# The second norm's sums taken into the mix, p2's second half turned in 64-row halves, the stores of x1 issued by SyncE

## The diff under test

- The window means, their sums and the deviations of the second norm are formed by `window_sums` for the windows that are complete: two pairs of windows behind slot 21, one behind slot 28, the last behind slot 31. The deviations are taken from the window's own mean; behind the exchange only the difference of window mean and group mean, squared, is added, on 8 columns.
- The last factors come in three pieces (`NORM_PIECES`), the last behind the fourth gate of p2's rest, and GpSimd waits for the pieces that a unit needs.
- The second half of p2 is turned by 64-row transposes into both banks, with three buffers for the copied units instead of two. Its slots use banks 6, 7 and 2, 3, the second norm's small products bank 4. Its first two units are turned behind slots 28 and 29 instead of 30 and 31, and ScalarE copies unit u+2 ahead of the sigmoid of u instead of behind it.
- The stores of x1 are issued by SyncE, among its loads of z2.
- The statistics of z2's chunk 4 move from the first norm to slots 0 to 2, the root behind slot 3, its factors behind slot 5.

```diff
+        p2_out3 = [*aT, Z[:, 3 * NPX:3 * NPX + UNIT * TILE]]
...
+        small_bank, small_bank_2 = 6, 4
...
+        SUMS_AT = {21: (2, 2), MIXSLOTS - 4: (0, 1), MIXSLOTS - 1: (1, 1)}
+        NORM_PIECES = ((0, 1), (1, WB // 2), (WB // 2, WB))
...
+        def norms_of(unit):
+
+            if set_of(unit) == Z13:
+                return len(NORM_PIECES)
+            return 1 if chunk_of(unit) % CHUNKS_SET < CHUNKS_SET // (WB // 2) else 2
...
-                return (2 + 2 * (g % 2)) * BANK, g - 1
+                return ((2, 4) if g < UNITS_SET // 2 else (6, 2))[g % 2] * BANK, g - 1
...
-            return set_of(unit) in (Z13, P3)
+            return set_of(unit) in (Z13, P3) or UNITS_SET // 2 <= unit < UNITS_SET
...
-            return g5_out[unit % 3] if by_halves(unit) else aT[unit % 2]
+            return (p2_out3 if unit < UNITS_SET else g5_out)[unit % 3] if by_halves(unit) else aT[unit % 2]
...
-                for n in range(4, CHUNKS_SET):
-                    load(n)
+                load(GN_STATS)
+                for n, k in enumerate(MIX_ORDER):
+                    if n == 3:
+                        load(GN_STATS + 1)
+                        load(GN_STATS + 2)
+                    if n == 9:
+                        load(GN_STATS + 3)
+                    wb, h0 = k // PER_WB, k % PER_WB * MIX_H
+                    to_cols, to_rows = xr[k][:, 0:CHUNK // 2], xr[k][:, CHUNK // 2:CHUNK]
+                    stored = st_S if k in X_S else st_A if k in X_A else st_Z if k in X_Z else st_B
+                    sp.wait_ge(x1_r, 2 * n + 2)
+                    sp.dma_start(x1_cols[:, (wb * ROWWIN + h0) * C:(wb * ROWWIN + h0 + MIX_H) * C], to_cols).then_inc(stored, 16)
+                    sp.dma_start(view(x1_rows, (h0 // 2 * WB // 2 + wb) * TILE, [[WB // 2 * TILE, MIX_H // 2], [1, TILE]]),
+                                 view(to_rows, 0, [[TILE, MIX_H // 2], [1, TILE]])).then_inc(stored, 16)
...
-                            pool.wait_ge(norm_3 if s == P3 else norm_r, 1)
+                            pool.wait_ge(*((norm_3, 1) if s == P3 else (norm_r, norms_of(unit))))
...
+                def group_mean(x, o, n, b=small_bank):
 
                     pe.wait_ge(gn_in, n)
-                    o = bank[small_bank][:, o:o + WB]
+                    o = bank[b][:, o:o + WB]
...
+                        wait(pe, evac, unit if by_halves(unit - 1) else unit - 1)
...
-                keep_clock(7, 7)
+                keep_clock(4, 7)
...
-                    if MIXSLOTS - 10 <= m < MIXSLOTS - 2:
+                    if MIXSLOTS - 10 <= m < MIXSLOTS - 4:
                         keep_clock(2, 0)
-                    if m >= MIXSLOTS - 2:
-                        turn(half + m - MIXSLOTS + 2)
+                    if MIXSLOTS - 4 <= m < MIXSLOTS - 2:
+                        turn(half + m - MIXSLOTS + 4)
...
-                        pe.wait_ge(x1_r, MIXSLOTS - 1 + u - half)
+                        pe.wait_ge(x1_r, MIXSLOTS - 2 + u - half)
                     project(u)
                     if u == half:
-                        group_mean(gq[:, 0:WB], 3 * WB, 4)
-                    if u == half + 2:
-                        group_mean(gq[:, 0:WB], 4 * WB, 5)
+                        pe.wait_ge(x1_r, MIXSLOTS)
+                        group_mean(gq[:, 0:WB], 3 * WB, 4, small_bank_2)
+                    if u == half + 1:
+                        group_mean(gq[:, 7 * WB:8 * WB], 4 * WB, 5, small_bank_2)
...
-                    elif s == P2:
...
+                        if s == P2:
+                            act.wait_ge(st_Z, 32 * len(X_Z))
+                            act.wait_ge(proj, max(unit - 2, UNITS_SET // 2))
+                        elif s == Z13 and unit % UNITS_SET < 3:
...
-                root(GN_STATS)
...
-                    if part == 1:
-                        stored = st_S if k in X_S else st_A if k in X_A else st_Z if k in X_Z else st_B
-                        act.wait_ge(x1_r, m + 1)
-                        act.dma_start(x1_cols[:, (wb * ROWWIN + h0) * C:(wb * ROWWIN + h0 + MIX_H) * C], to_cols
-                                      ).then_inc(stored, 16)
-                        act.dma_start(view(x1_rows, (h0 // 2 * WB // 2 + wb) * TILE, [[WB // 2 * TILE, MIX_H // 2], [1, TILE]]),
-                                      view(to_rows, 0, [[TILE, MIX_H // 2], [1, TILE]])).then_inc(stored, 16)
+                    if m == 3:
+                        root(GN_STATS)
...
-                    if m >= MIXSLOTS - 2:
-                        copy_turned(half + m - MIXSLOTS + 2)
+                    if MIXSLOTS - 4 <= m < MIXSLOTS - 2:
+                        copy_turned(half + m - MIXSLOTS + 4)
 
                 for u in range(half, UNITS_SET):
+                    copy_turned(u + 2)
                     if u == half + 4:
                         act.wait_ge(gn_var, 2)
                         act.activation(t_a, t_b, ACT.Sqrt).then_inc(gn_root, 1)
                     sigmoid(u)
                     if u < LIN_UNITS:
                         copy_linear(u)
-                    copy_turned(u + 2)
...
-                p_stats(GN_STATS, [0, 1])
...
-                p_stats(GN_STATS, [2])
...
                 dve.wait_ge(gn_root, 1)
...
+                m_mean, m_var = gq[:, 0:WB], gq[:, 6 * WB:7 * WB]
+
+                def window_sums(wb, n):
+
+                    def both(x, at, step, dims):
+                        return view(x, at + wb * step, [[WB // 2 * step, 2], [step, n], *dims])
+
+                    mean_w, sum_w, var_w = (both(x, 0, 1, []) for x in (m_mean, s1, m_var))
+                    mean_h = both(m_mean, 0, 1, [[0, ROWWIN]])
+                    mu_w, t_w = (both(x, 0, ROWWIN, [[1, ROWWIN]]) for x in (mu, t_a))
+                    fill = [[3 * SLOT_H, n * ROWWIN // SLOT_H], [3, 2]]
+                    filled = 3 * ((WB // 2 + wb) * ROWWIN + SLOT_H - 2) + 1
+                    link(dve.tensor_copy(view(m_tuples, filled, fill), view(m_tuples, filled - 3 * 2, fill)))
+                    link(dve.tensor_tensor(mu_w, both(m_tuples, 1, 3 * ROWWIN, [[3, ROWWIN]]),
+                                           both(bias_x, 0, 1, [[0, ROWWIN]]), ALU.add))
+                    link(dve.tensor_reduce(sum_w, mu_w, AXIS.X, ALU.add))
+                    ins = dve.tensor_scalar(mean_w, sum_w, 1.0 / ROWWIN, None, ALU.mult)
+                    if wb == MIX_ORDER[-1] // PER_WB:
+                        ins.then_inc(gn_in, 1)
+                        dve.wait_ge(gn_in, 4)
+                    else:
+                        link(ins)
+                    link(dve.tensor_tensor(t_w, mu_w, mean_h, ALU.subtract))
+                    link(dve.tensor_tensor(t_w, t_w, t_w, ALU.mult))
+                    link(dve.scalar_tensor_tensor(t_w, both(m_tuples, 2, 3 * ROWWIN, [[3, ROWWIN]]), 1.0 / C, t_w,
+                                                  ALU.mult, ALU.add))
+                    link(dve.tensor_reduce(sum_w, t_w, AXIS.X, ALU.add))
+                    link(dve.tensor_scalar(var_w, sum_w, 1.0 / ROWWIN, None, ALU.mult))
+
+                s1 = gq[:, 5 * WB:6 * WB]
                 for m in range(MIXSLOTS):
                     k, part = MIX_ORDER[m // 2], m % 2
+                    if m < 3:
+                        p_stats(GN_STATS, ([0, 1], [2], [3])[m])
...
-                    if m == 1:
+                    if m == 5:
                         p_norm_of(GN_STATS)
                     for n, last in MIX_STATS.items():
                         if last - 4 < m <= last:
                             p_stats(n, [m - last + 3])
                         if m == last + 2:
                             p_norm_of(n)
...
+                    if m in SUMS_AT:
+                        dve.wait_ge(m_bn, m + 1)
+                        dve.wait_ge(st_Z, 32 * len(X_Z))
+                        window_sums(*SUMS_AT[m])
...
-                link(dve.tensor_copy(view(others, 1, others.ap[1:]), view(others, 1 - 3 * 2, others.ap[1:])))
-                link(dve.tensor_tensor(view(mu, 0, of_wb), m_means, view(bias_x, 0, all_h), ALU.add))
-                link(dve.tensor_reduce(s1, view(mu, 0, of_wb), AXIS.X, ALU.add))
-                dve.tensor_scalar(gq[:, 0:WB], s1, 1.0 / ROWWIN, None, ALU.mult).then_inc(gn_in, 1)
+                m_squares = view(m_tuples, 2, of_tuples)
+                q2 = gq[:, 7 * WB:8 * WB]
                 dve.wait_ge(gn_mm, 4)
-                link(dve.tensor_copy(gm, bank[small_bank][:, 3 * WB:4 * WB]))
-                link(dve.tensor_tensor(view(t_a, 0, of_wb), view(mu, 0, of_wb), view(gm, 0, all_h), ALU.subtract))
-                link(dve.tensor_tensor(t_a, t_a, t_a, ALU.mult))
-                link(dve.scalar_tensor_tensor(view(t_a, 0, of_wb), m_squares, 1.0 / C, view(t_a, 0, of_wb),
-                                              ALU.mult, ALU.add))
-                link(dve.tensor_reduce(s1, view(t_a, 0, of_wb), AXIS.X, ALU.add))
```

(59 more changed lines are left out.)

## The program it belongs to

```python
def _gn(v, G=32, eps=1e-05):   # x is (2, 64, 256, 256): over channels, rows and 8 columns
    g = v.reshape(B_, H_, W_, G, C_ // G)
    return ((g - mean(g, (1, 2, 4))) / sqrt(var(g, (1, 2, 4)) + eps)).reshape(v.shape)

# _L0: windows of 4 x 4 pixels, mixed by a 16 x 16 matrix;  _L1, with z1 = x:
a, b_, c = _ln(z1), _ln(z2), _ln(z3)         # over the 64 channels of a pixel
z12 = _lin(a, l1) * sigmoid(_lin(a, g1))
z13 = _lin(a, l2) * sigmoid(_lin(a, g2))
p2 = _lin(b_, l3) * sigmoid(_lin(b_, g3))
p3 = _lin(c, l4) * sigmoid(_lin(c, g4))
z = einsum('bikc,bkjc->bijc', p2, z12) + einsum('bikc,bjkc->bjic', p3, z13)
z = elu(sigmoid(_lin(a, g5)) * _lin(_ln(z), l5))

x = x + _L0(_gn(x))                          # the mix gives this x ("x1")
x = x + _L1(_gn(x))                          # the second norm is the _gn here
```

## Baseline

| | |
|---|---|
| time, median of 3 runs | 464.13 us (462.37 to 467.1) |
| the profiled execution | 464.58 us, its slowest core's span 462.8 us |
| spans of the 8 cores | 452.3 to 462.8 us |
| granted TensorE clock, mean by core | 0.961 to 0.976 |
| busy, share of the span | PE 86%, DVE 81%, POOL 63%, ACT 60% |
| DMA | 94.17 MB, mean 203 GB/s |
| chain that ended last | PE 55%, DVE 10%, ACT 8%, POOL 6%, issue 4%, ACTq 3%, DMA 2% |

### Its profile

The page is one execution under the profiler, slowest core; times in us unless marked ns, Lnnn a source line. Parts: engine busy times, 40 slices in busy tenths (PEclk is TensorE's granted clock), DMA queues, the critical chain, the costliest instruction groups (busy, mean ns, idle before and its releaser), DMA issues.

```text
span 462.8 us, 10445 instructions; the slowest of 8 cores (452.3 to 462.8 us)
## 1 busy us (share of the span) xinstructions
PE 397.0 (86%) x3860; PEld 318.8 (69%) x3860; DVE 373.4 (81%) x940; ACT 278.1 (60%) x579; POOL 289.9 (63%) x247
## 2 busy tenths in 40 slices
PE   0687669996989697989999899999999998997993
PEld 0265458432345576767878689988888888997892
DVE  2989998876989444567776999279999997699795
ACT  0145754564667565677767635487777776234794
POOL 0699793520643737779980049049999990793596
PEclk9999899997999887999999999999999999999998
DMA  7999993399999545566795761055444522804885
GB/s 224 330 344 343 343 334 99 107 219 345 309 255 303 167 121 174 183 203 230 212 290 145 256 231 76 1 183 185 183 185 183 184 93 61 215 1 140 191 282 207
DMA packets 48745, 94.17 MB, mean 203 GB/s; under 512 B 18740, under 2 KB 35510, under 8 KB 41016
## 3 DMA queue, kind: packets, MB, share of 16 engines
q1 hardware_dynamic: 27448, 72.54, 49.3%
q10 hardware_dynamic: 21248, 20.97, 14.5%
HBM read 68.34 MB, written 25.17 MB: 202 GB/s over the span
## 4 chain that ended last, share of the span: by engine, by line
PE 55%; DVE 10%; ACT 8%; POOL 6%; issue 4%; ACTq 3%; DMA 2%; POOLq 0%; DVEq 0%
PE ps L619 17%; PE ps L644 12%; PE ps L634 7%; PE ps L603 6%; DVE arena L959 5%; PE ps L593 5%; PE ps L696 5%; ACTq L872 2%; DMA sg_d<-arena 2%; ACT arena L864 2%; POOL arena L566 2%; ACT arena L861 2%; POOL arena L504 1%; PE ps L762 1%; ACT arena L792 1%
## 5 line engine op out<-in xcount | busy, mean ns | idle before, releaser
L495 POOL TENSOR_TENSOR arena<-arena 128x512 f32<-128x512 f32 x126 | 158.0, 1274 | 126.9 <-DVE arena L977 67.9
L619 PE MATMUL ps<-arena 64*128 64x128 f32 x1536 | 115.2, 290 | 1.7 <-ACT arena L792 0.8
L619 PEld LDWEIGHTS ps<-arena 64*128 64x128 f32 x1536 | 99.2, 194 | 8.4 <-issue 5.9
L800 ACT ACTIVATE arena<-ps 128x512 f32<-128x512 f32 x96 | 57.4, 598 | 49.8 <-PE ps L619 23.9
L792 ACT ACTIVATE arena<-ps 128x512 f32<-128x512 f32 x128 | 76.0, 597 | 4.1 <-PE ps L593 2.3
L1010 DVE TENSOR_TENSOR arena<-arena 128x512 f32<-128x512 f32 x73 | 72.3, 1001 | 0.1
L1025 DVE TENSOR_TENSOR arena<-ps,arena 128x512 f32<-128x512 f32 x76 | 51.6, 682 | 25.1 <-ACT arena L800 25.1
L696 PE MATMUL ps<-arena 128*128 128x512 f32 x128 | 61.5, 622 | 7.5 <-ACT arena L864 7.2
L959 DVE BATCH_NORM_STATS2 arena<-arena 128x6 f32<-128x128 f32 x256 | 53.6, 280 | 11.9 <-DMA arena<-z 11.8
L593 PE MATMUL ps<-arena 128*128 128x128 f32 x256 | 44.6, 303 | 21.0 <-ACT arena L792 19.3
L498 POOL TENSOR_TENSOR arena<-arena 128x512 f32<-128x512 f32 x55 | 59.8, 1087 | 4.3
(11 more groups left out here) (126 smaller groups left out, 478.1 us busy)
## 6 DMA issues: line engine op xcount, KB each, us to landing
arena<-z SPq DMA_DIRECT2D x24, 1024.0 KB, 7.3
arena<-x SPq DMA_DIRECT2D x16, 1024.0 KB, 20.8
x_cols<-arena ACTq DMA_DIRECT2D x16, 512.0 KB, 5.0
x_rows<-arena ACTq DMA_DIRECT2D x16, 512.0 KB, 6.4
arena<-x_cols SPq DMA_DIRECT2D x8, 1024.0 KB, 6.8
arena<-x_rows SPq DMA_DIRECT2D x8, 1024.0 KB, 5.4
sg_d<-arena ACTq DMA_DIRECT2D x16, 256.0 KB, 6.3
arena<-x_cols SPq DMA_DIRECT2D x16, 256.0 KB, 7.0
```

The source lines that it names most:

```text
L495: pool.tensor_tensor(x, x, factor_ap(unit, shift_p, shift_3, shift_x), ALU.add).then_inc(shifted, 1)
L619: ins = pe.matmul(o, x, w, start=True, stop=True)
L800: act.activation(dst, src, ACT.Sigmoid).then_inc(sig, 1)
```

## Measured

The edit cost 0.70% of the run time.

| | before | after |
|---|---|---|
| median of 20 runs | 463.68 us (460.93 to 467.64) | 467.16 us (465.09 to 476.68) |
| ratio to before, 95% interval | | 1.0070 (1.0042 to 1.0097) |
| profiled: spans of the 8 cores | 452.3 to 462.8 us | 458.4 to 463.9 us |

The changed kernel is slower by 0.7%, about 3.2 us. The forecast was 6 us the other way. Some runs of any of these kernels are longer because cores of one die get a lower clock (in the run of 476.68 us two cores had 0.90); the ratios leave the clearly slow ones out.

A forecast was written before the change was run, and what follows sets the result against it. VectorE was taken to bound the mix, with a serial norm behind it; 5.2 + 1.0 + 1.5 - 1.0 = 6.7 us less, against 0 to 1.5 us given back by the mix, so about 6 us: 458 us, between 452 and 465.

The forecast's parts named there:

- The added work was to fill the holes and the mix to end between 1 us earlier and 2 us later: In the mix: about 10 us more VectorE work fills idle holes (about 9.5 us); the mix gives back 0 to 1.5 us.
- ScalarE's DMA issues of 4.61 and 3.05 us: In the mix: part of VectorE's about 9.5 idle us came from ScalarE sitting in these issues, which the change hands to SyncE.
- The statistics of z2's chunk 4, moved out of the first norm into the mix: In the mix: estimated 4 us of added VectorE work, taken from the stretch ahead of the mix.
- 5.2 us less between the mix and the variance: Behind the mix: VectorE keeps about 1.2 of 3.1 us and 0.6 of some 3.9 us of deviations, so 5.2 us less.
- ScalarE's order may take 1 us back: Second norm: ScalarE's order still puts the root behind four units, which may cost 1 us of the gain.
- A part of the reciprocals held back, 1 us less: Second norm, behind the root: part of the last reciprocals is held back, saving 1 us on the serial path.
- 1.5 us from the 64-row transposes: p2's second half: turned units take 0.47 instead of 0.70 us of TensorE, 1.5 us over 12 to 16 back-to-back units.
- The adverse case of the forecast: Added sums wait on each other, mix ends 8 us later, turning banks tie TensorE to ScalarE; 470 us; over 1% slower: 0.11.

## Afterwards

### Why the prediction was wrong

The forecast was 458 us; 467.2 us were measured, 0.7% (0.4 to 1.0%) above the kernel before. The main cause is shown: the change puts VectorE work into the mix, the stage that VectorE paces, and makes it 6.2 us longer, while the stages behind it give back 3.0 us. With the second norm's sums alone taken out of the mix again the kernel took 463.9 us, ratio 1.0001 (0.9963 to 1.0038).

- **The added work was to fill the holes and the mix to end between 1 us earlier and 2 us later.** This is the step that failed. The mix ended 6.4 us later (at 160.5 instead of 154.1 us, medians of the cores). VectorE's busy time there rose by 8.2 us on the core read, and only 2.5 us of its 10.4 idle us were filled. Idle time is no room for work unless the work stands in the engine's order ahead of what it waits for. The longest hole, 4.3 us, stood ahead of one instruction and waited for the load of a z2 chunk; it was 4.4 us afterwards. The forecast had put part of the idle time down to ScalarE's DMA issues of 4.61 and 3.05 us. These left ScalarE, and the large hole stayed. The change also brought a new wait into the mix: its two early units are turned into one pair of banks, and TensorE stood 2.45 to 3.01 us for ScalarE's copy of the first.
- **The statistics of z2's chunk 4, moved out of the first norm into the mix.** They were counted as a load on the mix, rightly (eight pairs of pixels in 1.60 us and four in 0.87 and 0.88 us, 3.3 us in all), but nobody gained where they left: the mix weights begin at 79.9 us before and 80.1 us after, since they had filled waits for TensorE. Put back alone they gave 464.7 us, ratio 1.0010 (0.9977 to 1.0042).
- **5.2 us less between the mix and the variance.** 1.5 us came (11.0 to 9.5 us, medians). On core 4, which the forecast read, it was 4.1 us (13.9 to 9.8), but not by the terms of the sum: VectorE's own work there was to shrink from 7.0 to 1.8 us and stayed at 7.1 (2.5 ahead of the first exchange, 4.6 behind it); what went was its wait of 4.24 us for TensorE's first mean, which the forecast had kept, and which was only 1.4 to 2.1 us on six of the cores. The last pair of windows' deviations were forgotten on this path: they stand between the first and the second exchange in VectorE's order. And they met GpSimd, which was normalizing z2's last chunk, itself late because the mix was: 1.08 to 1.25 us for operations of 0.29 to 0.32 us, 3.3 us over four of them. With GpSimd held back they took 0.33 us and the variance came 2.7 us sooner; the kernel took 467.6 us all the same, but GpSimd's gates of the units ahead came late by that edit and held ScalarE's root, so what the stretching cost the kernel stays open. The Trainium skill (SBUF — State Buffer, "Who interferes with whom") says that VectorE instructions with two SBUF inputs and GpSimd's reads exclude one another and that a reduction with one input never contends; the trace agrees, with 0.29 us for the reduction beside GpSimd and without it.
- **ScalarE's order may take 1 us back.** 2.2 us were lost between variance and reciprocal (5.7 to 7.9 us), and on the core read ScalarE reached the root 5.2 us after the variance was there. Units 18 and 19, whose sigmoids stand ahead of the root, now wait for the second exchange (it moved ahead of unit 18's projection): on that core unit 17's projection began 1.7 us later than before, unit 18's 4.2 us. A copy moved ahead of the root too. With the root two units earlier the reciprocal began 5.7 us sooner and z12 2.0 us; the kernel took 465.6 us, ratio 1.0039 (1.0008 to 1.0071), which is not clear of the change's own interval.
- **A part of the reciprocals held back, 1 us less.** Right: 3.1 us became 2.1 us.
- **1.5 us from the 64-row transposes.** The stretch from VectorE's first gate to z12 became 2.7 us shorter. With 128-row transposes, one bank for each unit and two buffers put back it took 26.0 instead of 23.6 us. That leans to the forecast's side, but the edit changed more than the form, and the kernel's ratio then, 1.0092 (1.0057 to 1.0126), doesn't tell the two apart.

The adverse case of the forecast, 470 us, had both of its links, each smaller than it said. The sums don't fit and the mix ends late, by 6.4 us where it said 8. The single pair of turning banks does tie TensorE to ScalarE's copies, by 2.45 to 3.01 us on all cores near the end of the mix; with one bank for each unit again that wait was gone and the mix 1.1 us shorter (79.3 instead of 80.4 us, on another chip).

With the sums behind the mix, the statistics back in the first norm and the root two units earlier the kernel was faster than the one before, ratio 0.9953 (0.9918 to 0.9988). That doesn't show what the rest of the change is worth once the mix is relieved, as neither kernel has the root at that place. In the mix the edits didn't add up: it was as long (75.5 us) as with only the sums taken out, although 3.3 us more work had left it. VectorE's waits took most of that, and one of them, 3.2 to 4.8 us near the end, follows TensorE's 2.7 us behind ScalarE's copy of an early unit. Behind the mix VectorE stood 3.29 us for GpSimd's gate of the units ahead. Neither wait was removed in a run. The stores' move to SyncE was never run alone, so its worth stays open.

### What to carry to other kernels

Before moving work into another stage's idle time, look up for each hole which instruction it stands ahead of and what that one waits for; only work that can be placed right there is free, and other work in a stage that its engine paces costs most of its length (here 8.2 us of it made the mix 5.7 us longer on the core read). When buffers are shared anew, look up who has to empty them and what stands ahead of that in its order. What had filled a wait brings nothing when it leaves. Where a serial path crosses engines, shortening one link is worth nothing until the next engine's own order reaches it; look for the idle time of the consumer and for what the producer did instead.

### What the runs showed of the hardware

- A VectorE operation on 128 columns with two SBUF inputs takes 0.29 to 0.32 us alone and 1.08 to 1.25 us beside a run of GpSimd operations of 1.04 us each, 0.76 to 0.93 us more every time. The same addition on 512 columns takes 0.84 us alone and 1.66 us beside GpSimd, 0.82 us more: a short operation pays about as much as a long one. Even a tensor_scalar on 2 columns took 0.64 us instead of 0.17.
- The long issue moved with the stores: one of ScalarE's took 4.61 us before (at 103.02), one of SyncE's 5.50 us after (at 104.07), at about the same place of the mix, while the DMA engines were busy all the time (share 1.03 between 100 and 110 us in both). What held the issue was not run alone. SyncE's timeline after:

```profile
104.07 5.50 SPq L467 DMA_DIRECT2D x_cols<-arena  x1
109.61 0.46 SPq L468 DMA_DIRECT2D x_rows<-arena  x1
```

- The granted clock of TensorE between the end of the mix and the norm was 0.74 after and 0.82 before. In both kernels projections after the waits of the exchange ran at the lower of the two levels (2.0 instead of 1.1 us a unit); after, TensorE had stood 1.88 and 0.88 us for VectorE's two inputs just ahead of them.
